# Expert weight loads issued one expert at a time up to the third rank, in a decoder layer with self-attention, cross-attention and eight experts

**Profile.** The page is one execution under the profiler, slowest core; times in us unless marked ns, Lnnn a source line. Parts: engine busy times, 40 slices in busy tenths (PEclk is TensorE's granted clock), DMA queues, the critical chain, the costliest instruction groups (busy, mean ns, idle before and its releaser), DMA issues.

```text
span 1123.8 us, 28590 instructions
## 1 busy us (share of the span) xinstructions
PE 1068.1 (95%) x11089; PEld 920.0 (82%) x11089; DVE 670.2 (60%) x1318; ACT 646.4 (58%) x873; POOL 553.0 (49%) x678
## 2 busy tenths in 40 slices
PE   7899999999999988999999998999999999999996
PEld 7777777777777766777777777899999999999995
DVE  4487888888888878788877888423424222222221
ACT  2465666565666655777766776554455444444441
POOL 5535355453445233433655666567754544444442
PEclk9999999999999999999998999999999999999998
DMA  8574644636454532666665757775532333333322
GB/s 216 152 187 105 173 119 114 167 94 173 108 137 133 131 88 66 167 178 175 125 153 136 177 146 228 210 160 57 47 52 48 49 50 49 52 50 48 48 43 24
DMA packets 174562, 130.22 MB, mean 116 GB/s; under 512 B 60810, under 2 KB 162927, under 8 KB 174432
## 3 DMA queue, kind: packets, MB, share of 16 engines
q1 hardware_dynamic: 155280, 106.79, 36.4%
q0 software_dynamic: 15840, 18.77, 12.1%
q10 hardware_dynamic: 3312, 2.85, 0.9%
HBM read 88.29 MB, written 40.08 MB: 114 GB/s over the span
## 4 chain that ended last, share of the span: by engine, by line
PE 48%; DMA 7%; DVE 1%; ACT 1%; issue 1%; SPq 1%; POOL 1%; POOLq 0%; ACTq 0%
PE ps_scores L1991 22%; PE ps_out L2026 11%; DMA weights<-q_scr 3%; PE ps_turn L1854 3%; DMA q_scr<-qp 2%; PE ps_misc L1886 2%; PE ps_out L1866 2%; PE ps_scores L1841 2%; PE ps_misc L1807 1%; PE ps_turn L1970 1%; DMA weights<-k_scr 1%; PE ps_misc L1874 1%; SPq L1503 1%; PE ps_scores L1834 1%; DMA out<-y,out_row 1%
## 5 line engine op out<-in xcount | busy, mean ns | idle before, releaser
L1991 PEld LDWEIGHTS ps_scores<-xgT,weights 128*128 128x128 f32 x2240 | 260.3, 192 | 3.3
L1991 PE MATMUL ps_scores<-xgT,weights 128*128 128x128 f32 x2240 | 262.0, 275 | 0.0
L2508 DVE TENSOR_TENSOR gate<-ps_scores,silu 128x512 f32<-128x512 f32 x70 | 48.4, 692 | 237.7 <-ACT silu L2239 237.6
L959 ACT ACTIVATE weights<-ps_scores 128x1024 f32<-128x1024 f32 x128 | 127.0, 1023 | 81.7 <-PE ps_scores L631 64.4
L2239 ACT ACTIVATE silu<-ps_scores 128x512 f32<-128x512 f32 x70 | 41.8, 597 | 198.8 <-PE ps_scores L1991 198.7
L2026 PE MATMUL ps_out<-w2s,gate 128*128 x552 | 130.6, 380 | 0.0
L2232 ACT COPY weights<-weights 128x2048 f32 x68 | 129.9, 1911 | 0.0
L2026 PEld LDWEIGHTS ps_out<-w2s,gate 128*128 128x128 f32 x552 | 99.6, 191 | 10.5
L1133 DVE TENSOR_REDUCE sa_rowmax<-ps_turn 128x8 bf16<-128x1024 f32 x64 | 77.8, 1216 | 36.1 <-PE ps_turn L608 36.1
L964 ACT CAST weights<-ps_scores 8x1024 bf16<-8x1024 f32 x64 | 64.3, 1004 | 54.8 <-PE ps_scores L622 54.8
L1677 POOL DMA_INDIRECT table<-entry,slot_i x64 | 64.9, 1014 | 41.9 <-PE ps_out L1866 18.2
(11 more groups left out here) (332 smaller groups left out, 2131.4 us busy)
## 6 DMA issues: line engine op xcount, KB each, us to landing
weights<-w_scr SPq DMA_DIRECT2D x60, 256.0 KB, 4.1
weights<-q_scr SPq DMA_DIRECT2D x96, 128.0 KB
ks<-w_scr SPq DMA_DIRECT2D x24, 256.0 KB, 4.0
weights<-k_scr SPq DMA_DIRECT2D x48, 120.0 KB
w_scr<-wp SPq DMA_DIRECT2D x7, 768.0 KB, 3.9
q_scr<-qp SPq DMA_DIRECT2D x14, 384.0 KB
weights<-in_w1T SPq DMA_DIRECT2D x10, 512.0 KB, 7.3
weights<-in_w3T SPq DMA_DIRECT2D x10, 512.0 KB, 8.7
```

Of the source, the lines that this page charges most:

```text
L959: act.activation(probs[s % 2][:], m.scores[s % 2][:], ACT.Exp, scale=SCALE).then_inc(exped, 1)
L1991: mm = pe.matmul(h_ps[r % 2][:, j, c, :], weights[:, j, k, c * P:(c + 1) * P], xgT[r % 2][:, k, :], start=(k == 0), stop=(k == DT - 1))
```

**Old kernel.**

| what | value |
|---|---|
| time, median of 3 runs | 1122.6 us (1122.44 to 1123.62) |
| profiled execution: its own time, its span | 1125.66 us, 1123.8 us |
| PE busy | 1068.1 us, 95% of the span |
| DVE, ACT, POOL busy | 670.2, 646.4, 553.0 us |
| granted TensorE clock, mean | 0.989 of full speed |
| HBM traffic | 114 GB/s over the span |

**Reference program.**

```python
x = x + self_attention(layernorm(x))                 # 16 heads, windows of 128, plus global tokens
x = x + cross_attention(layernorm(x), ctx, ctx, mask)  # 16 heads, 120 context rows
xf = layernorm(x).reshape(-1, 256)
probs = softmax(xf @ router_w.T)
top_p, top_i = top_k(probs, 2)
top_p = top_p / sum(top_p)
cw = sum(top_p[..., None] * one_hot(top_i, 8), axis=1)
for e in range(8):                                   # hidden width 512
    h = silu(xf @ w1[e].T) * (xf @ w3[e].T)
    out = out + cw[:, e:e+1] * (h @ w2[e].T)
x = x + out
```

**Modification.** Each of the first loads of expert weights is issued once the one ahead of it has landed: rank 1 behind rank 0, tile 1's load behind rank 1, tile 2's behind tile 1's, rank 2 behind tile 2's, rank 3 behind rank 2. Rank 2 moves from before the last row to after the last row's scores, and the store of row 14 (`store_x(NB - 2)`) moves to between the two loads for tiles 1 and 2. From rank 4 on nothing is changed.

```diff
             if b == NB - 2:
                 sp.wait_ge(ordered, 4)
                 load_rank(0)
+                sp.wait_ge(w13_in[0], 32)
                 load_rank(1)
-                load_rank(2)
+        sp.wait_ge(w13_in[1], 32)
         sp.wait_ge(listed, 2)
         sp.wait_ge(scored, UPR * (NB - 1))
         load_first(1)
+        store_x(NB - 2)
+        sp.wait_ge(first_in[0], 32)
         load_first(2)
-        store_x(NB - 2)
         sp.wait_ge(scored, UPR * NB)
+        sp.wait_ge(first_in[1], 32)
+        load_rank(2)
+        sp.wait_ge(w13_in[2], 32)
         load_rank(3)
         load_rank(4)
         store_norm(NB - 2)
```

**Forecast.** The prediction took TensorE to bound the kernel where the change acts; little back from spreading early loads and 5 us of idle TensorE before tile 3's product gave 1127.6 us, range 1124.6 to 1130.6 us.

**After the run.** The kernel needs nearly the same time, 0.46% more.

The changed kernel takes 1127.79 us (median of 37 runs, 1120.83 to 1133.71); the kernel before takes 1121.84 us in the same comparison (37 runs, 1118.3 to 1129.07). The ratio is 1.0046, 95% interval 1.0033 to 1.006: slower by 3.7 to 6.7 us of 1122, 5.2 us by the ratio itself (the two medians lie 5.95 us apart).

A forecast was written before the change was run, and what follows sets the result against it.

The forecast's parts named there:

- The early spreading gives back little: Before tile 0's product, 684 to 714 us: TensorE idles only about 2 us, so spreading the early loads can give back little.
- The chain starts at the store and takes three pairs: Behind row 14's store (710.72 us), tile 2's load, rank 2, rank 3 follow serially, 6.5 to 7.5 us each, landing about 733.
- 5 us of idle TensorE: At tile 3: its copy waits for rank 3, so its product begins at about 736.5 instead of 731.53 us.
- Nothing behind it can take it back: After tile 3's late product: TensorE is dense to the end, so the 5 us of idle time stay lost.
- The way to the other side: Pairs land in about 5 us, rank 3 by 727.5, no stall, up to 1 us back: 1122 us; chance within 0.2% 0.10.

**Why the prediction was right.**

The forecast was 1127.6 us, 5 us slower; measured were 1127.79 us and a ratio of 1.0046, 5.2 us of 1122. The path was right (three loads in a row, the copy for tile 3, idle TensorE); that the size came out so closely is in part luck, since two errors of opposite sign met in it.

**The main cause.** Tile 3's weights come too late. The copy for tile 3 needs ranks 0 to 3; the change issues the load for tile 2, then rank 2, then rank 3, each only after the one ahead has landed, and it starts this chain behind the store of row 14. TensorE then stands idle for 2.9 to 3.7 us before tile 3's first product (two profiles of the changed kernel), where it had no gap before. With only the two waits around rank 2's load (the late waits) taken out, everything else left as changed, the ratio to before was 0.9997 (0.9978 to 1.0017) and the gap 0; with only the two early waits taken out it stayed at 1.0056 (1.0037 to 1.0074), gap 3.7 us. So the late waits are the cause, and not the early ones. Rank 2's later place costs nothing without them, and it is what gives the chain its third pair: with rank 2 put back before the last row and the other waits kept, the ratio was 1.0003 (0.9981 to 1.0026), though 2 of its 12 executions took 1128.74 and 1131.97 us where the other ten took at most 1120.89 us, and the slowest, which was profiled, had a gap of 4.2 us.

**"The early spreading gives back little."** Right within the interval: with the late waits out and the early ones kept, the time was that of the kernel before (0.9978 to 1.0017). The reading under it was off: TensorE idled for 3.0 us between 684 and 714 us of the kernel before, not for about 2.

**"The chain starts at the store and takes three pairs."** Right in the trace: store at 705.27 us, loads issued at 706.16, 714.12 and 719.50 us. The forecast took 6.5 to 8 us for a pair; measured were 8.0, 5.4 and 6.6 us, in sum 20 us, where 21 were forecast. Counted from tile 0's product, the copy was forecast to start at 17.7 us and started at 16.5 and 17.3 us in two profiles. That the store's place is needed for the loss is not shown: with the store put back behind tile 2's load one profile had no gap, but the ratio was 1.0047 (1.0019 to 1.0074).

**"5 us of idle TensorE."** The term was over-sized: tile 3's product shifted by 3.0 and 3.8 us. From the copy's start to the product the forecast took 3.5 us; it was 2.7 us. The 5.0 us are too large by 2.0 and 1.1 us, of which 0.8 us are these hand-overs and the rest is rank 3 landing earlier than forecast. Following the copy to the product was the right way to count: the copy may start up to 13.5 us behind tile 0's product without delaying anything (9.8 us before the change), and in all five profiles with a gap TensorE lost just what lay beyond.

**What the forecast left out.** Behind the gap the granted clock can fall to half. In one profile of the changed kernel it did not (32 matmuls of tile 3 in 3.84 us), in the other it did (6.42 us), and with it 2.7 us more were lost. Sum of the parts: 3.1 us in the first profile and 6.5 us in the second, around the 5.2 us of the ratio. The right total thus came from a gap taken 1 to 2 us too large and a clock cost, nothing in one profile and some 2.7 us in the other, that was missing.

**"Nothing behind it can take it back."** Right: from tile 0's product to the end of the span the changed kernel took 2.65 and 6.36 us longer than before, as gap and clock give it, within 0.5 us. The copies for the next four tiles started 0.5 to 2.7 us late for their weights too in the first profile, but no further idle time of TensorE came of it.

**The way to the other side** (pairs landing in 5 us, no stall) did not come: one pair did land in 5.4 us, the others took longer.

On a second chip the changed kernel was slower by a ratio of 1.0085 (1.0059 to 1.011). Its profiled execution, one of the fastest there, accounts for 6.4 us; where the rest of the 9.3 us between the medians there (1120.55 and 1129.89 us) lies is open. The price of a pair behind a wait varied from 5.4 to 9.4 us among the runs, and with one more expert put ahead of rank 3 the gap grew to 13.65 us (ratio 1.0133); longer pairs of this kind would do it, but that is argued, not shown.

**What to carry to other kernels.**

Waiting for one load before the next is issued makes each of them cost its full issue-to-landing time (here 5.4 to 9.4 us for 1 MB that moves in under 3 us); count how many of them stand in a row before the first use and compare the sum with the room that this use has. Here the copy that needs the last load could start 3.7 us later for nothing, and three pairs in a row went beyond it by 3 to 4 us. When a stall is priced in a kernel bound by TensorE, add a term for the time at half clock behind it (here 0 to 2.7 us), and don't compare spans of single executions: align the traces at a common instruction and compare the stages.

**What the runs showed of the hardware.**

The granted clock behind a gap. After 2.86 us of idle TensorE (changed kernel, first profile) it stayed at 1.00; after 3.67, 3.74, 4.17 and 13.65 us it was at 0.50 (1.2 GHz) for part of what followed, and tile 3's products took 5.2 to 6.5 us instead of 3.7. The fall can come when the matmuls run again: behind the gap of 3.74 us they began at 728.86 us, and the clock was 1.00 until 730 us, 0.63 from 730 to 731 us and 0.50 from 731 to 733 us. The Trainium skill, page "TensorE: Matmul & The Clock Gate", section "HAM oscillation — how this bites in real kernels", describes the same: waits for data let the clock fall, and the products behind them pay. The traces agree, at up to 2.7 us for one stall.

Executions of one kernel differ, and the difference goes with such falls of the clock. Of 29 executions of the kernel before on one chip, the nine with a mean granted clock of 0.995 or more took 1115.55 to 1117.59 us, the four at 0.991 or less 1122.4 to 1123.75 us. In the profile before, windows from 600 us on (cross-attention) show a short idle stretch and then half clock:

```profile
601.00:602.00 1.00, 0.00 (x0) 0.00 (x0) 0.00 (x0) 0.00 (x0) 0.71 (x1) 0.88 0.82 245
602.00:603.00 1.00, 0.20 (x3) 0.23 (x4) 0.00 (x0) 0.00 (x0) 0.00 (x0) 0.50 1.03 351
603.00:604.00 1.00, 1.00 (x11) 0.94 (x9) 0.15 (x2) 0.00 (x0) 0.00 (x0) 0.50 0.75 223
...
608.00:609.00 1.00, 1.00 (x4) 0.76 (x4) 0.00 (x0) 1.00 (x3) 0.96 (x1) 0.71 0.48 117
609.00:610.00 1.00, 0.90 (x12) 0.68 (x10) 0.71 (x2) 0.34 (x1) 0.00 (x0) 1.00 0.21 61
```

TensorE is idle for some 2.3 us here, less than in the gap of 2.86 us that left the clock at 1.00; the clock falls within the idle stretch (0.88 from 601 to 602 us) and is at half until past 608 us. So the length of a gap alone does not tell, in these traces, whether the clock falls. In the first profile of the changed kernel the clock is 1.00 in every stretch from 500 to 708 us. Over the eight profiles tile 0's product began anywhere from 708.58 to 715.34 us, ahead of which the edits change no more than the order and the waits of transfers in the last two rows. It was 708.58 to 711.16 us in the four profiles with a clock of 1.00 in all stretches of 20 us from 560 to 700 us, and 711.05 to 715.34 us in the four with a dip there. That spread is larger than the effect of the change, which is why its sign could not be read from the two spans: the changed kernel's was the shorter one.
